# A four-layer kernel on one core: attention two tiles ahead, the key search moved to another PSUM bank, and a new order on each engine

**Profiler page.** One profiled execution on the slowest core, in us unless ns is written; L12 is line 12 of the kernel. 1 busy time (PEld: TensorE's weight loads), 2 busy tenths in 40 slices (PEclk: granted clock), 3 DMA queues, 4 the chain that ended last, 5 costly groups with the idle time before them and its releaser, 6 DMA issues.

```text
span 1606.3 us, 27234 instructions
## 1 busy us (share of the span) xinstructions
PE 1270.6 (79%) x8884; PEld 806.7 (50%) x8885; DVE 1043.5 (65%) x2366; ACT 1056.2 (66%) x1806; POOL 97.1 (6%) x128
## 2 busy tenths in 40 slices
PE   4657667678778888788887877876579999999992
PEld 2435545434334444344443433422146669999992
DVE  4497788788898898988989889866730005221212
ACT  0232233397988979889789798899879993333330
POOL 1000000000000000000000000001320000130003
PEclk9678788799999999999999999987779999999996
DMA  6930000000000000000000000006223334565543
GB/s 199 367 133 0 0 0 0 1 1 3 0 3 3 1 11 1 2 2 0 2 2 9 3 0 2 3 0 253 101 85 115 129 105 174 198 242 177 182 160 115
DMA packets 54264, 111.84 MB, mean 70 GB/s; under 512 B 6952, under 2 KB 42152, under 8 KB 46632
## 3 DMA queue, kind: packets, MB, share of 16 engines
q1 hardware_dynamic: 51112, 102.44, 18.4%
q0 software_dynamic: 3072, 8.39, 1.5%
HBM read 80.04 MB, written 30.67 MB: 69 GB/s over the span
## 4 chain that ended last, share of the span: by engine, by line
PE 31%; issue 22%; ACT 22%; DVE 20%; POOL 2%; ACTq 2%; DMA 1%; SPq 1%; DVEq 0%; POOLq 0%
ACT arena L628 18%; PE pa L1826 8%; PE pf L1845 8%; PE pr L1675 4%; PE pf L1653 3%; DVE arena L1022 2%; DVE arena L1017 2%; ACT arena L598 2%; DVE arena L883 1%; PE pf L1633 1%; ACT arena L699 1%; PE pf L1613 1%; PE pf L1638 1%; DVE arena L886 1%; POOL arena L555 1%
## 5 line engine op out<-in xcount | busy, mean ns | idle before, releaser
L628 ACT ACTIVATE arena<-arena 128x512 f32<-128x512 f32 x1248 | 779.4, 732 | 54.6 <-PE pr L1675 47.4
L1675 PE MATMUL pr<-arena 128*32 128x512 f32 x2496 | 351.7, 637 | 108.4 <-ACT arena L628 108.2
L699 ACT ACTIVATE arena<-pa,arena 128x128 f32<-128x128 f32 x368 | 105.2, 409 | 156.6 <-PE pa L1826 156.0
L1675 PEld LDWEIGHTS pr<-arena 128*32 128x32 f32 x2496 | 60.2, 111 | 252.9 <-ACT arena L628 197.2
L1826 PEld LDWEIGHTS pa<-arena 128*128 128x128 f32 x1472 | 172.0, 193 | 12.7 <-issue 10.1
L1826 PE MATMUL pa<-arena 128*128 128x128 f32 x1472 | 174.8, 277 | 0.6 <-DVE arena L1401 0.6
L1845 PE MATMUL pf<-arena 128*128 x736 | 167.6, 381 | 0.0
L1845 PEld LDWEIGHTS pf<-arena 128*128 128x128 f32 x736 | 136.3, 190 | 25.9 <-issue 9.2
L566 ACT ACTIVATE arena<-arena 128x1232 f32<-128x1232 f32 x32 | 39.3, 1229 | 148.9 <-DVE arena L886 148.9
L1401 DVE COPY arena<-pf 128x256 f32<-128x256 f32 x46 | 19.5, 424 | 158.2 <-PE pf L1815 158.2
L1409 DVE TENSOR_TENSOR arena<-pf,arena 128x256 f32<-128x256 f32 x46 | 19.5, 424 | 146.8 <-PE pf L1845 144.4
(11 more groups left out here) (265 smaller groups left out, 1768.3 us busy)
## 6 DMA issues: line engine op xcount, KB each, us to landing
arena<-in_w SPq DMA_DIRECT2D x54, 1024.0 KB, 5.0
rows_d<-arena SPq DMA_DIRECT2D x1, 16640.0 KB, 55.5
arena<-rows_d SPq DMA_DIRECT2D x46, 128.0 KB, 4.1
outs_d<-arena SPq DMA_DIRECT2D x46, 128.0 KB, 2.0
arena<-in_x SPq DMA_DIRECT2D x2, 1024.0 KB, 11.0
out<-arena SPq DMA_DIRECT2D x8, 256.0 KB, 2.3
rho_d<-arena SPq DMA_DIRECT2D x64, 20.0 KB
arena<-rho_d SPq DMA_DIRECT2D x4, 320.0 KB, 3.2
```

The source lines that it names most:

```text
L628: nc.scalar.activation(ring[:, k % RING, :], feat_t[:, u, c, :], ACT.Tanh, bias=col).then_inc(h_ready, 1)
L699: v = nc.scalar.activation(hid_t[par][:, n], hid_acc[:, n], ACT.Gelu_apprx_tanh, bias=bias_up[:, bass.ds(e * FC + f, 1)])
L1675: v = mm(pr[32 * j:32 * j + 32, :], window[:, c, 31 - r:63 - r], ring[:, kk % RING, :], start=r == 0 and c == 0, stop=last)
```

**Starting point.**

| What | us |
|---|---|
| time, median of 3 runs | 1606.21 |
| profiled execution, its own time | 1608.19 |
| its span | 1606.3 |
| VectorE busy in the span | 1043.5 |
| ScalarE busy in the span | 1056.2 |
| TensorE busy in the span | 1270.6 |
| first long pass (`ffn_picked`) of tile 0, start | 86.1 |
| first long pass of tile 15, start | 1034.4 |
| chain entries at one point of three plain tiles (129.48, 187.71, 245.65), apart | 58 |
| `ffn_pq` on the chain in three fused tiles (887.62, 952.61, 1017.28), apart | 65 |
| wait of VectorE for the constants' DMA at the start | 13.79 |

**Computes.**

```python
x = x + tanh(g_xattn[0]) * xattn0(layernorm(x), ctx, mask)       # 16 heads over 154 context rows
x = x + tanh(g_ffn[0])   * ffn0(layernorm(x))                    # dense part + product-key experts
x = x + tanh(g_xattn[1]) * xattn1(layernorm(x), q_mask, ctx)     # additive attention
x = x + tanh(g_ffn[1])   * ffn1(layernorm(x))                    # 8 experts, top 2

# ffn0, for each row: 4 heads, two key lists of 64, the best 8 of 8 x 8 sums, an expert of 1024 for each
scores_xy, idx_xy = top_k(einsum('pbthn,hkpn->pbthk', q, keys), 8)
scores, pk = top_k((sx[..., :, None] + sy[..., None, :]).reshape(b, t, h, 64), 8)
w = silu(einsum('btd,bthkd->bthk', hidden, de[indices]) * softmax(scores))
out = silu(hidden @ W_up.T) @ W_down.T + einsum('bthk,bthkd->btd', w, ue[indices])

# xattn1: a tanh for every row, context row and feature
h = tanh(txt_proj[:, None, :, :] + feat_proj[:, :, None, :] + b)
rho = einsum('bftd,d->bft', h, w[:, 0])                          # then a softmax over the context rows
```

**Change tried.**

- `front` becomes `front_plain` and `front_tanh`. Both take the attention of tile i+2 (and the norm, query and first scores of tile i+3) instead of i+1 (and i+2). The attention of tiles 0 and 1 stands ahead of the loop; the last two tiles have none in their bodies (before: the last one).
- The key search of tile i+1 uses the attention's fourth bank, `pa[:, 3, :]`, and stands among tile i's long passes. The wait of the dense product for the search's reading is gone.
- VectorE loses instructions: the three additions of the norm's epsilon go to GpSimd, the attention's output bias becomes a one-row product on TensorE, and the multiplication by FAR and the maximum of `ffn_rows` become one instruction, with the array in another order of axes.
- The small tables load from ScalarE's queue (11 of 19), and the late weights have a semaphore of their own.
- The order of the calls on VectorE, ScalarE and TensorE is new in both bodies.

In the diff, of the loop bodies only the new ones are shown (the old one is above).

```diff
-        FUSED = [(4, 2, 0, 0, 0, 0), (6, 1, 0, 2, 0, 1), (7, 1, 0, 3, 1, 1), (8, 4, 1, 0, 1, 1), (12, 2, 2, 0, 1, 1),
-                 (14, 1, 2, 2, 1, None), (15, 1, 2, 3, None, None)]
+        FUSED = [(4, 1, 0, 0, 0, 0), (5, 1, 0, 1, 0, 1), (6, 2, 0, 2, 1, 1), (8, 4, 1, 0, 1, 1), (12, 1, 2, 0, 1, 1),
+                 (13, 1, 2, 1, 1, None), (14, 1, 2, 2, None, None), (15, 1, 2, 3, None, None)]
 
...
-            small = [(ident, t["ident"]), (ctx_t, t["ctx_t"]), (wk, t["wk_t"]), (wv, t["wv_t"]), (w_txt, t["w_txt"]),
-                     (even_odd, t["even_odd"]), (bk, t["bk"]), (bq, t["bq"]), (b_txt, t["b_txt"]),
-                     (w_rho, t["w_rho"]), (w_router, t["w_router"]), (before, t["before"]), (gate_w, t["gate_w"]),
-                     (gate_bias, t["gate_bias"].partition_broadcast(P)), (q_mask, t["q_mask"].partition_broadcast(P)),
-                     (bias_up, t["bias_up"]),
-                     (bv, t["bv"].partition_broadcast(P)), (bo, t["bo"].partition_broadcast(P)),
-                     (gate[:, 0:4], t["gates"].partition_broadcast(P))]
+            small = [(ctx_t, t["ctx_t"]), (w_txt, t["w_txt"]), (wk, t["wk_t"]), (wv, t["wv_t"]), (b_txt, t["b_txt"]),
+                     (bk, t["bk"]), (ident, t["ident"]), (even_odd, t["even_odd"])]
...
             def rstd_a(i):
                 pool.wait_ge(a_var_ready, i + 1)
+                nc.gpsimd.tensor_tensor(a_var, a_stat[:, 1:2], eps, ALU.add).then_inc(a_eps_added, 1)
+                pool.wait_ge(a_eps_added, i + 1)
                 nc.gpsimd.tensor_tensor(a_rstd, a_var, neg_half[:, 0:1], ALU.pow).then_inc(a_rstd_ready, 1)
...
+            tables = [(gate[:, 0:4], t["gates"].partition_broadcast(P)), (bv, t["bv"].partition_broadcast(P)),
+                      (gate_w, t["gate_w"]), (bq, t["bq"]), (bo, t["bo"].partition_broadcast(P)),
+                      (q_mask, t["q_mask"].partition_broadcast(P)), (w_rho, t["w_rho"]),
+                      (gate_bias, t["gate_bias"].partition_broadcast(P)), (w_router, t["w_router"]),
+                      (before, t["before"]), (bias_up, t["bias_up"])]
+            assert len(tables) == TABLES
+            for dst, src in tables:
+                act.dma_start(dst, src).then_inc(tables_in, 16)
+            act.wait_ge(tables_in, 16 * TABLES)
...
-                nc.scalar.copy(pq_t, pf[:, 1, :]).then_inc(pq_ready, 1)
+                nc.scalar.copy(pq_t, pa[:, 3, :]).then_inc(pq_ready, 1)
...
+            def front_plain(i):
+                j, l = i + 1, i + 2
+                ffn_up_silu(i)
+                att_exp(l, 0)
                 ffn_exp(i)
+                att_exp(l, 1)
+                att_prob_t(l, 0)
+                att_prob_t(l, 1)
+                att_prob_t(l, 2)
+                att_prob_t(l, 3)
+                att_prob_t(l, 4)
+                ffn_last_silu(i)
+                att_o(l)
+                ffn_u_silu(i, 0)
+                ffn_u_silu(i, 1)
+                ffn_pq(j)
+                ffn_w_t(i, 0)
+                ffn_w_t(i, 1)
+
+            def front_tanh(i, tanh, two):
+                l = i + 2
+                rows = lambda k0, k1: tanh_rows(*tanh, k0, k1)
+                rows(0, 6)
+                ffn_exp(i)
+                rows(6, 24)
+                ffn_up(i)
+                rows(24, 30)
+                if two:
+                    att_exp(l, 0)
+                rows(30, 38)
+                if two:
+                    att_exp(l, 1)
+                rows(38, 42)
+                ffn_last(i)
+                rows(42, 50)
+                ffn_u(i, 0)
+                ffn_u(i, 1)
+                rows(50, ROUND)
...
             def att_norm(i):
-                xi = row_of(i)
-                att_link(i, 1, nc.vector.bn_stats(a_bn, xi), plain=True)
-                att_link(i, 2, nc.vector.bn_aggr(a_stat, a_bn))
-                nc.vector.tensor_scalar(a_var, a_stat[:, 1:2], EPS, None, ALU.add).then_inc(a_var_ready, 1)
+                nc.vector.bn_stats(a_bn, row_of(i)).then_inc(an_step, 1)
+                dve.wait_ge(an_step, i + 1)
+                nc.vector.memset(carrier, 0.0)
+                nc.vector.bn_aggr(a_stat, a_bn).then_inc(a_var_ready, 1)
 
...
-                att_link(i, 6, nc.vector.tensor_tensor(proj, pa[:, 2, 0:D], bo, ALU.add))
-                att_link(i, 7, nc.vector.scalar_tensor_tensor(xi, proj, gate[:, 4:5], xi, ALU.mult, ALU.add), plain=True)
+                att_link(i, 4, nc.vector.scalar_tensor_tensor(xi, pa[:, 2, 0:D], gate[:, 4:5], xi, ALU.mult, ALU.add), plain=True)
...
             def ffn_norm(i):
                 first_link(i, 1, nc.vector.bn_stats(f_bn, row_of(i)), plain=True)
-                first_link(i, 2, nc.vector.bn_aggr(f_stat, f_bn))
-                nc.vector.tensor_scalar(f_var, f_stat[:, 1:2], EPS, None, ALU.add).then_inc(f_var_ready, 1)
+                nc.vector.bn_aggr(f_stat, f_bn).then_inc(f_var_ready, 1)
...
-                nc.vector.tensor_copy(scores, pf[:, 1, :]).then_inc(sims_read, 1)
+                nc.vector.tensor_copy(scores, pa[:, 3, :]).then_inc(sims_read, 1)
...
-            def ffn_rows(i):
-
-                t8_ = t8.rearrange("p (h i) -> p h i", h=PH)
-                c4 = cmp16.rearrange("p (h x i) -> p h x i", h=PH, x=NX)
-                nc.vector.tensor_reduce(t8_, gb4, AX.X, ALU.min)
-                ffn_link(i, 8, nc.vector.tensor_tensor(c4, idx_f.rearrange("p (h i) -> p h i", h=PH).unsqueeze(2).broadcast_to([P, PH, NX, 8]),
-                                                        iota16.unsqueeze(1).unsqueeze(3).broadcast_to([P, PH, NX, 8]), ALU.not_equal))
-                ffn_link(i, 9, nc.vector.tensor_scalar(cmp16, cmp16, FAR, None, ALU.mult))
-                ffn_link(i, 10, nc.vector.tensor_tensor(c4, c4, t8_.unsqueeze(2).broadcast_to([P, PH, NX, 8]), ALU.max))
-
-                ffn_link(i, 11, nc.vector.tensor_reduce(t16_, c4, AX.X, ALU.min))
+            def ffn_row_hits(i):
+
+                nc.vector.tensor_reduce(t8.rearrange("p (h i) -> p h i", h=PH), gb4, AX.X, ALU.min)
+                ffn_link(i, 8, nc.vector.tensor_tensor(c3, idx_f.unsqueeze(1).broadcast_to([P, NX, 32]),
+                                                        iota16.unsqueeze(2).broadcast_to([P, NX, 32]), ALU.not_equal))
+
+            def ffn_row_limits(i):
+                ffn_link(i, 9, nc.vector.scalar_tensor_tensor(c3, c3, FAR, t8.unsqueeze(1).broadcast_to([P, NX, 32]), ALU.mult, ALU.max))
+
+            def ffn_row_least(i):
+                ffn_link(i, 10, nc.vector.tensor_reduce(t16_.rearrange("p h x -> p x h"), c3.rearrange("p x (h i) -> p x h i", h=PH), AX.X, ALU.min))
 
...
+            def front_plain(i, u):
+                j, l, m = i + 1, i + 2, i + 3
+                ffn_norm(j)
+                att_norm(m)
+                att_shift(l, 0)
+                ffn_xn(j)
+                ffn_picked(i)
+                att_shift(l, 1)
+                ffn_columns(i)
+                ffn_gated(i)
+                ffn_weigh_last(i)
+                ffn_weigh(i, 0)
+                ffn_weigh(i, 1)
+                att_scale(l)
+                ffn_xn_t(j)
+                ffn_last_sum(i)
+                att_xn(m)
+                att_att_t(l)
+                ffn_sum(i, 0, True)
+                ffn_sum(i, 1)
+                att_add(l)
+                ffn_best(j)
+                ffn_grid(j)
+                ffn_shift(j)
+                ffn_limits(j)
+                ffn_add(i, True)
+                att_xn_t(m)
+                last_norm(i)
+                ffn_row_hits(j)
+                last_xn(i)
+                att_q(m)
+                last_xn_t(i)
+                ffn_row_limits(j)
+                ffn_row_least(j)
+                ffn_feat(i, u)
...
+            def front_tanh(i, u, tanh, one, two, three):
+                j, l, m = i + 1, i + 2, i + 3
+                ffn_picked(i)
+                if two:
+                    att_shift(l, 0)
+                ffn_columns(i)
+                ffn_up(i)
                 if one:
+                    ffn_norm(j)
+                if two:
+                    att_shift(l, 1)
                 ffn_gated(i)
+                if two:
+                    att_prob_t(l, 0)
+                ffn_weigh_last(i)
+                if two:
+                    att_prob_t(l, 1)
                 if one:
                     ffn_xn(j)
+                ffn_silu(i, 2)
+                ffn_weigh(i, 0)
+                if two:
+                    att_prob_t(l, 2)
+                ffn_weigh(i, 1)
+                if two:
+                    att_prob_t(l, 3)
                 if one:
                     ffn_xn_t(j)
                 if two:
+                    att_prob_t(l, 4)
+                ffn_silu(i, 0)
+                ffn_silu(i, 1)
+                if one:
                     ffn_pq(j)
+                if two:
+                    att_o(l)
+                ffn_sum(i, 0, False)
+                ffn_sum(i, 1)
+                if two:
```

(210 more changed lines are left out.)

261 lines of the change are left out of this document (88 added, 173 removed).

**Forecast.** VectorE was taken to bound the loop: savings of 40 us (fused tiles), some 5 (tile 14) and 22 (plain), against a start longer by perhaps 10 less 4, net some 60 us, gave 1548 us, 1515 to 1585 us 8 times in 10.

**Outcome.** Faster: a run takes 4.4% less time than it did.

The changed kernel takes 1537.95 us (median of 4 runs, 1534.48 to 1539.1) against 1606.06 us before on the same chip: a ratio of 0.9563, 95% interval 0.9551 to 0.9574, or 68 us less. The profiled execution is its fastest (1534.48 us), and that of before one of its slower ones (1608.19 us), so the two traces differ by 73.7 us of span, somewhat more than the medians.

What follows compares the result with a forecast made beforehand.

Steps and rivals of the forecast that it cites:

- Two thirds of the waits come back: Fused tiles: two thirds of VectorE's 4.3 us of waits return, 65 us become about 61; plain tiles 58 become about 52.5.
- Tile 14, without attention: Tile 14 loses its attention and saves some 5 us more, since ScalarE then bounds it.
- The removed work, 1.3 us a tile, counts in full: VectorE, each tile: multiplication 0.43 us, bias 0.42 us and three short additions go, about 1.3 us in all.
- VectorE bounds the loop: Loop: VectorE is busy 115.7 of 130 us in a fused stretch, 97.3 of 120 us in a plain one.
- The longer start: Ahead of the loop: tile 1's attention costs perhaps 10 us, of which the shorter constant load gives back 4.
- The stage behind tile 15: After the loop: the stage is unchanged by the change.
- The rival, a blocked TensorE order (1640 us): Fused tiles: attention waiting for VectorE holds up tanh products, ScalarE stops; 2 us a tile, about 1640 us; slower: chance 0.10.

**Why the prediction was right, and where its reasons were not.**

The forecast was 1548 us, faster, in a range of 1515 to 1585; measured were 1537.95 us. That filled waits would give the gain was right. That the sum came out so near is in part luck: its errors had opposite signs. In the traces the loop gave 94.3 us where 67 were forecast, and the start and the end took 20.6 where 6 were forecast. And removed work, some 20 us of the forecast at 1.3 us in each of 15 tiles, gave almost nothing, while the waits gave more than their part.

Here a tile is 128 rows, and it is counted from the start of VectorE's first long pass over it to that of the next one. Tiles 0 to 3 are plain; fused tiles, from 4 on, also carry a round of the tanh of layer 1, in groups of four.

**The main cause is the place of the key search.** With the whole search of the next tile put back behind this tile's expert weights, and everything else of the change left in, the kernel took 1632.22 us: 94 us more than the change, and 25 us more than the kernel before in its own comparison (ratio 1.0155). With only VectorE's choice among the similarities put back late, and the search's products early, it took 1605.14 us, 67 us more. In each tile VectorE hands the summed expert weights to TensorE and waits for the expert output (6.9 us at most in a plain tile before). The choice of the next tile's keys, some 7 us of small VectorE instructions, now runs in that time, and the wait is 0.16 us. The answer also comes sooner, since the search's products no longer stand in TensorE's order between the weights and the output: 12.3 us after the hand-over in tile 1 before, at most 7.4 after. The two kernels with the search or the choice late keep an order that was not tuned for it, and their mean TensorE clock in tiles 4 to 13 was 0.91 against 0.96, so 94 us is the cost of the move in this order. The clock is not the main reason: with the choice late, a fused tile at 0.95 still took 64.9 us, where one of the change at 0.96 took 58.8.

**"Two thirds of the waits come back": right, and too little.** VectorE's idle time fell from 46.2 to 19.3 us in the four plain tiles (232.4 less 186.2, 195.2 less 175.9), where 22 us of time were forecast and 37.2 came. Of these, 4.5 us are a matter of counting: a plain body now has 4.5 us of norms and shifts ahead of its first pass (94.18 to 98.65 us), and the body of tile 4 has none. In tiles 4 to 13 the idle time fell from 75.1 to 43.0 us; 40 us of time were forecast and 49.5 came. Tile 14, without attention, gave 7.6 us where some 5 were forecast; there ScalarE is busy for 51.4 of 53.3 us, so that it bounds this tile, as the forecast had it.

**"The removed work, 1.3 us a tile, counts in full": this step failed.** Its size was right: VectorE's busy time fell by 27.9 us over the kernel (1043.5 to 1015.6), and by 19.4 us with those instructions alone taken out of the kernel before. But that kernel was no faster (ratio 1.0011, 0.9986 to 1.0036), and putting the instructions back into the changed one cost 1.5 us by the medians (1539.44 us, inside the noise): the other changes alone gave the whole 68 us. Two things are seen in the old order. Where VectorE waits for TensorE in every tile, less work ahead of the wait only made the wait longer: three fused tiles at the same clock as before got 0.43 us shorter for 1.2 us of work, which is the one instruction that stood clear of the waits, and others got longer. And the detours lengthened chains: with the bias as a TensorE product the attention's sum waited 1.3 us a tile, where it was 0.2, and in the change the last norm waits 0.6 us a tile for GpSimd's epsilon and power. In ten fused tiles 12.1 us less work became 13.5 us more waiting (88.6 of 656.3 us idle against 75.1 of 655.0); two of these tiles ran at a lower granted clock. In the new order the traces put the removed work at some 12 us in tiles 4 to 14, part of it at a lower clock; the plain tiles and the start, with the detours, give 4.6 back and the end 3.0. How much of the loop's gain is due to the removed work is not shown more closely.

**"VectorE bounds the loop": not as meant before the change, nearly right after it.** At 89% busy VectorE had other work to do than what it waited for, and the order stood in the way. After the change it is 96% busy in a fused tile, and 1.22 us of added VectorE work made such a tile, where it isn't the first of a group, 1.06 us longer on average between the two traces (8.4 us in all by the medians). The Trainium skill, Perfetto Trace Analysis, section Identifying the Most-Contended Engine, advises to find the busiest engine by occupancy and to improve that first. In the loop this was VectorE, and this case agrees that it was the engine to improve. But less work on it was not the improvement that paid: 19.4 us less gave no measurable gain, and filling its waits gave 68.

**What the prediction did not see.** ScalarE begins a new group's tanh only when the last tile of the group ahead has its features; the kernel's semaphore says so. So tiles 4, 8 and 12 still take 64 to 66 us where their neighbours take 58 to 60: ScalarE stands still for 8.75 us ahead of tile 8's tanh, and VectorE waits up to 6.0 us for the dense tanh queued behind it, 14.7 us in these three tiles. Before, this wait was 3.4 us in three. The longer start was forecast at 6 us net and took 12.6, 1.6 of them because 4.5 us of tile 0's body now stand ahead of its first pass where 2.9 did; the constants came 2.8 us earlier (10.97 against 13.79 us), where the forecast had 4. All kernels here with attention two tiles ahead start with 96.6 to 98.7 us, all others with 86.1 to 86.7.

**The stage behind tile 15 was forecast as unchanged and took 8.0 us more between the two traces.** 5.1 of them lie in one stretch with the same VectorE and ScalarE work, at a lower granted TensorE clock. The kernel before with the bank alone moved also had 575.6 us there, against 571.9, so this is not shown to come from the change.

**The rival, a blocked TensorE order (1640 us), did not come about.** By it an attention product that waits for VectorE would have held up the tanh products, filled the ring and stopped ScalarE. ScalarE's tanh in tiles 4 to 14 waited 20.0 us for TensorE to free the ring, against 37.0 before, and no wait of VectorE for TensorE in a fused tile is longer than 1.3 us.

**The bank and attention two tiles ahead showed no gain by themselves.** The bank alone: 1607.3 us, ratio 1.0. With attention two tiles ahead but the search late, plain tiles took 56.5 us on average and fused ones 66.4, about as before the change (58.1 and 65.5), and the start was 11.4 us longer. Both serve the early search: the next tile's search reads rows that its attention must have finished, and an early search with attention one tile ahead was not tried. Nor were the moved table loads and the late weights' semaphore tried alone.

**What to carry to other kernels.**

A high busy share does not say that an engine's work sets the time. If the engine waits in every round for an answer from another one, taking work out of it may only lengthen the wait, as 0.8 of 1.2 us did in three tiles here; look for independent work of the next round that can stand between the question and the answer, and see what has to run further ahead to make it independent. Once the engine is nearly full, its instructions count nearly one for one (1.06 us for 1.22 us, between two traces), and a detour through another engine can cost what it saves where somebody waits for its result.

**What the runs showed of the hardware.**

A float32 product over one row took as long as one over 128 rows, 426 against 405 ns. Of the attention's output product in the trace after (360 to 900 us):

```profile
L1673 PE MATMUL pa<-arena 128*128 128x256 f32 x36 | 10.2, 405 | 0.0
L1671 PE MATMUL pa<-arena 1*128 1x256 f32 x18 | 6.3, 426 | 0.0
```

On GpSimd, the addition of epsilon to one element a partition took 191 ns by the profile, and the power behind it 551 ns, or 960 ns in the last norm; what made it longer there is not shown:

```profile
L527 POOL TENSOR_TENSOR arena<-arena 128x1 f32<-128x1 f32 x9 | 8.6, 960 | 0.7
L521 POOL TENSOR_TENSOR arena<-arena 128x1 f32<-128x1 f32 x9 | 5.0, 551 | 0.7
...
L525 POOL TENSOR_TENSOR arena<-arena 128x1 f32<-128x1 f32 x9 | 1.7, 191 | 119.2 <-DVE arena L978 119.2
```

Between the start of the last group's tanh and the first GELU, the same program had another granted TensorE clock, after the change and before it:

```profile
1004.50:1119.30 114.80, 78.21 (x397) 28.79 (x398) 69.19 (x255) 92.79 (x153) 22.98 (x24) 0.64 0.34 131
```

```profile
1083.40:1193.10 109.70, 68.53 (x409) 24.89 (x404) 69.15 (x255) 92.71 (x153) 23.39 (x24) 0.75 0.36 137
```

The mean lies between its two levels, 1.2 GHz (0.5) and 2.4 GHz (1.0). At 0.64 TensorE is busy for 78.2 us with this work, at 0.75 for 68.5, and the stretch is 5.1 us longer, though VectorE and ScalarE are busy for the same time to 0.1 us. What moved the clock was not tested.
